# Two halves for the feature rows, gathered rows and indices of a feature-interaction kernel

## What was changed

`idx`, `emb` and `rep` get a second half, used by groups in turn, and `gathered` becomes two semaphores. GpSimd computes the indices of group g+3 at the second tile of group g instead of the last one, and issues nine of its gathers there (three per tile) and the tenth at the first tile of group g+1. SyncE's `next_group` is taken apart: `x0_of` (store, reload, copies) of group g+1 is issued behind `factors` of group g, and only `factors` waits for the pairs of the group before. The loops take two groups per turn. TensorE and VectorE read the half of their group and are otherwise as before.

```diff
 AHEAD = 2
-GATHERS_EARLY = 3
-GATHERS_AT = (3, 1, 3, 0)
+GATHERS_EARLY = 9
+INDEX_TILE = 1
...
-        idx = sb("idx", [ROW_PARTS, GATHERS], i32)
-        emb = sb("emb", [ROW_PARTS, GATHERS * D])
+        idx = sb("idx", [ROW_PARTS, 2, GATHERS], i32)
+        emb = sb("emb", [ROW_PARTS, 2, GATHERS * D])
...
-        rep = sb("rep", [REP_ROWS, COLS])
+        rep = sb("rep", [REP_ROWS, 2, COLS])
...
-            def factors(g):
-
-                sp.wait_ge(x0_loaded, (g + 1) * (16 * X0_LOADS))
+            def factors(g, half):
+
+                if not (isinstance(g, int) and g == 0):
+                    sp.wait_ge(pair_ready, g * BLOCKS)
+                sp.wait_ge(x0_loaded, g * (16 * X0_LOADS) + 16 * X0_LOADS)
...
-            def next_group(g, at_once):
-                sp.wait_ge(pair_ready, g * BLOCKS)
-                sp.wait_ge(x0t_mm, g)
-                store_rows(g)
-                load_x0(g, at_once)
-                factors(g)
-
-            next_group(1, at_once=True)
-            with sp.Fori(2, GROUPS) as g:
-                next_group(g, at_once=False)
+            def x0_of(g, half, at_once):
+
+                if not (isinstance(g, int) and g < 2):
+                    sp.wait_ge(x0t_mm, g - 1)
+                store_rows(g, half)
+                load_x0(g, half, at_once)
+
+            x0_of(0, 0, at_once=True)
+            factors(0, 0)
+
+            x0_of(1, 1, at_once=True)
+
+            with sp.Fori(1, GROUPS - 2, 2) as odd:
+                for g, half in ((odd, 1), (odd + 1, 0)):
+                    factors(g, half)
+                    x0_of(g + 1, 1 - half, at_once=False)
+            factors(GROUPS - 1, 1)
...
-            def index(g, first=False):
-
-                if not first:
-                    pool.wait_ge(gathered, g * (16 * GATHERS))
-                pool.tensor_tensor(idx[:, :], ids_all[:, bass.ds(g * GATHERS, GATHERS)], table_at[:, :],
+            def index(g, half):
+
+                if not (isinstance(g, int) and g < 2):
+                    pool.wait_ge(gathered[half], (g - half) * (8 * GATHERS))
+                pool.tensor_tensor(idx[:, half, :], ids_all[:, bass.ds(g * GATHERS, GATHERS)], table_at[:, :],
                                    ALU.add).then_inc(index_ready, 1)
                 pool.wait_ge(index_ready, g + 1)
-                if not first:
-                    pool.wait_ge(emb_stored, g * 16)
+                if not (isinstance(g, int) and g < 2):
+                    pool.wait_ge(emb_stored, (g - 1) * 16)
...
-            def group(g, first=False, gathers=True, early=True):
+            def group(g, half, first=False, gathers=True, early=True):
                 for s in range(TILES_PER_GROUP):
                     t = g * TILES_PER_GROUP + s
-                    if early and s == TILES_PER_GROUP - 1:
-                        index(g + AHEAD + 1)
+                    if early and s == INDEX_TILE:
+                        index(g + AHEAD + 1, 1 - half)
...
-                    if gathers:
-                        begin = GATHERS_EARLY + sum(GATHERS_AT[:s])
-                        for i in range(begin, begin + GATHERS_AT[s]):
-                            gather(i)
-                    if early and s == TILES_PER_GROUP - 1:
-                        for i in range(GATHERS_EARLY):
-                            gather(i)
+                    if gathers and s < INDEX_TILE:
+                        for i in range(GATHERS_EARLY, GATHERS):
+                            gather(i, half)
+                    if early and s >= INDEX_TILE:
+                        for i in range(3 * (s - INDEX_TILE), 3 * (s - INDEX_TILE) + 3):
+                            gather(i, 1 - half)
```

More of the change, by code:

```diff
@@ L173, in tower_program @@
         index_ready = sem("index_ready")
-        gathered = sem("gathered")
+        gathered = [sem(f"gathered{half}") for half in range(2)]
         emb_stored = sem("emb_stored")
@@ L240, in _, with store_rows, load_x0 @@
             emb_rows = emb_dram.rearrange("p (i d) -> (p i) d", d=D)
[L242 to L247, removed]
+            def store_rows(g, half):
+                sp.wait_ge(gathered[half], (g + 2 - half) * (8 * GATHERS))
+                sp.dma_start(emb_dram[bass.ds(g * ROW_PARTS, ROW_PARTS), :], emb[:, half, :]).then_inc(emb_stored, 16)
+            def load_x0(g, half, at_once):
                 sp.wait_ge(emb_stored, (g + 1) * 16)
@@ L254, in load_x0 @@
                     if row == 0 or at_once:
-                        sp.dma_start(rep[row:row + n, :].rearrange("f (b d) -> f b d", d=D), src[0:n]).then_inc(x0_loaded, 16)
+                        sp.dma_start(rep[row:row + n, half, :].rearrange("f (b d) -> f b d", d=D), src[0:n]).then_inc(x0_loaded, 16)
                     else:
                         if row == F:
-                            sp.wait_ge(x0_loaded, g * (16 * X0_LOADS) + 16)
-                        sp.dma_start(rep[row:row + n, :], rep[0:n, :]).then_inc(x0_loaded, 16)
-            def factors(g):
-                sp.wait_ge(x0_loaded, (g + 1) * (16 * X0_LOADS))
+                            sp.wait_ge(x0_loaded, (g + 1) * (16 * X0_LOADS) - 16 * (X0_LOADS - 1))
+                        sp.dma_start(rep[row:row + n, half, :], rep[0:n, half, :]).then_inc(x0_loaded, 16)
+            def factors(g, half):
+                if not (isinstance(g, int) and g == 0):
+                    sp.wait_ge(pair_ready, g * BLOCKS)
+                sp.wait_ge(x0_loaded, g * (16 * X0_LOADS) + 16 * X0_LOADS)
                 for i in range(COPIES):
                     row = -i * BLOCKS % F
-                    sp.dma_start(shared[i * F:(i + 1) * F, SECOND_SLOTS, :], rep[row:row + F, :]).then_inc(first_ready, 16)
+                    sp.dma_start(shared[i * F:(i + 1) * F, SECOND_SLOTS, :], rep[row:row + F, half, :]).then_inc(first_ready, 16)
                 for b in range(1, BLOCKS):
@@ L270, in factors @@
                     k = (b - 1) % SECOND_SLOTS
[L271 to L275, removed]
-            def next_group(g, at_once):
-                sp.wait_ge(pair_ready, g * BLOCKS)
-                sp.wait_ge(x0t_mm, g)
-                store_rows(g)
-                load_x0(g, at_once)
-                factors(g)
-            next_group(1, at_once=True)
-            with sp.Fori(2, GROUPS) as g:
-                next_group(g, at_once=False)
+                    sp.dma_start(second[:, k, :], rep[b:b + PAIRS, half, :]).then_inc(second_ready[k], 16)
+            def x0_of(g, half, at_once):
[11 more added lines that the diff above has]
+            factors(GROUPS - 1, 1)
             sp.wait_ge(pair_ready, GROUPS * BLOCKS)
@@ L306, in _, with gather @@
             pool.wait_ge(ids_loaded, 16 * 2)
-            def index(g, first=False):
-                if not first:
-                    pool.wait_ge(gathered, g * (16 * GATHERS))
-                pool.tensor_tensor(idx[:, :], ids_all[:, bass.ds(g * GATHERS, GATHERS)], table_at[:, :],
+            def index(g, half):
+                if not (isinstance(g, int) and g < 2):
+                    pool.wait_ge(gathered[half], (g - half) * (8 * GATHERS))
+                pool.tensor_tensor(idx[:, half, :], ids_all[:, bass.ds(g * GATHERS, GATHERS)], table_at[:, :],
                                    ALU.add).then_inc(index_ready, 1)
                 pool.wait_ge(index_ready, g + 1)
-                if not first:
-                    pool.wait_ge(emb_stored, g * 16)
-            def gather(i):
+                if not (isinstance(g, int) and g < 2):
+                    pool.wait_ge(emb_stored, (g - 1) * 16)
+            def gather(i, half):
                 pool.indirect_dma_start(
-                    out=emb[:, i * D:(i + 1) * D], out_offset=None, in_=table,
-                    in_offset=bass.IndirectOffsetOnAxis(ap=idx[:, i:i + 1], axis=0),
-                ).then_inc(gathered, 16)
+                    out=emb[:, half, i * D:(i + 1) * D], out_offset=None, in_=table,
+                    in_offset=bass.IndirectOffsetOnAxis(ap=idx[:, half, i:i + 1], axis=0),
+                ).then_inc(gathered[half], 16)
             def diagonal(t, slot, first):
@@ L345, in _ @@
             for g in range(AHEAD):
-                index(g, first=g == 0)
+                index(g, g)
                 for i in range(GATHERS):
-                    gather(i)
+                    gather(i, g)
             pool.wait_ge(small_loaded, 16 * SMALL_LOADS)
-            index(AHEAD)
+            index(AHEAD, 0)
             for i in range(GATHERS_EARLY):
-                gather(i)
-            def group(g, first=False, gathers=True, early=True):
+                gather(i, 0)
+            def group(g, half, first=False, gathers=True, early=True):
                 for s in range(TILES_PER_GROUP):
                     t = g * TILES_PER_GROUP + s
-                    if early and s == TILES_PER_GROUP - 1:
-                        index(g + AHEAD + 1)
+                    if early and s == INDEX_TILE:
```

(42 more changed lines are left out.)

## The program it belongs to

```python
e = jnp.stack([tbl_0[ids[:, 0]], ..., tbl_38[ids[:, 38]]], axis=1)   # (512, 39, 16)

def _cin_layer(X0, Xi, W, b):
    H = W.shape[0]
    F0_, Fi = (X0.shape[1], Xi.shape[1])
    Wr = W.reshape(H, F0_, Fi)
    return jnp.einsum('hjk,bjd,bkd->bhd', Wr, X0, Xi) + b[None, :, None]
X0 = embedded_features
Xi = X0
res = []
for W, b in Ws:                                  # three layers
    Xi = _cin_layer(X0, Xi, W, b)
    res.append(Xi.sum(axis=2))
z = jnp.concatenate(res, axis=1)
h = jnp.concatenate([z, dense_ctx], axis=1)
h = jnp.maximum(h @ W_top1 + b_top1, 0.0)
h = jnp.maximum(h @ W_top2 + b_top2, 0.0)
y = h @ W_top3
```

## The kernel as it stood

| what | value |
|---|---|
| time, median of three runs | 719.68 us |
| the profiled execution's own time / its span | 717.55 us / 715.4 us |
| TensorE busy (matmuls) | 658.0 us, 92% |
| VectorE busy | 522.3 us, 73% |
| ScalarE busy | 489.9 us, 68% |
| GpSimd busy | 341.0 us, 48% |
| DMA queue of GpSimd (gathers, folds) | 39.9% of 16 engines' span |
| DMA queue of SyncE | 19.2% of 16 engines' span |
| chain that ended last, by engine | PE 50%, DMA 30%, SPq 10%, DVE 5% |
| mean granted TensorE clock | 0.979 |

### One profiled run, no edit

The page is one execution under the profiler, slowest core; times in us unless marked ns, Lnnn a source line. Parts: engine busy times, 40 slices in busy tenths (PEclk is TensorE's granted clock), DMA queues, the critical chain, the costliest instruction groups (busy, mean ns, idle before and its releaser), DMA issues.

```text
span 715.4 us, 11988 instructions
## 1 busy us (share of the span) xinstructions
PE 658.0 (92%) x2516; PEld 467.7 (65%) x2516; DVE 522.3 (73%) x1478; ACT 489.9 (68%) x1692; POOL 341.0 (48%) x308
## 2 busy tenths in 40 slices
PE   0689999898989899998989898989989899999998
PEld 0257767676767677676767676767767676786383
DVE  0349787677778786877777687868787788897591
ACT  2147868586777768686857677786868677798183
POOL 6765656364564656554545546465545442121000
PEclk9899999999999999999999999999999999999999
DMA  7447676567475766757565647676575766658100
GB/s 213 76 88 163 128 168 109 140 109 168 88 157 117 157 130 123 170 103 171 95 159 101 156 100 158 130 139 152 99 169 94 168 112 150 149 116 227 34 1 0
DMA packets 61939, 91.01 MB, mean 127 GB/s; under 512 B 34598, under 2 KB 38547, under 8 KB 61670
## 3 DMA queue, kind: packets, MB, share of 16 engines
q0 software_dynamic: 14192, 51.02, 39.9%
q1 hardware_dynamic: 47734, 39.85, 19.2%
HBM read 10.59 MB, written 1.28 MB: 17 GB/s over the span
## 4 chain that ended last, share of the span: by engine, by line
PE 50%; DMA 30%; SPq 10%; DVE 5%; issue 2%; POOL 2%; ACT 1%; DVEq 0%; ACTq 0%
PE t_bank L421 10%; PE x_bank L389 10%; PE t_bank L423 10%; PE t_bank L422 10%; DMA shared<-rep 9%; DMA rep<-rep 8%; DMA rep<-emb_scratch 6%; SPq L266 5%; DMA emb_scratch<-emb 5%; SPq L259 4%; PE small_bank L406 3%; DVE pairs L647 3%; POOL emb L319 2%; DVE prod L665 2%; DMA prod<-prod 1%
## 5 line engine op out<-in xcount | busy, mean ns | idle before, releaser
L561 ACT ACTIVATE prod<-t_bank,x0t 128x128 f32<-128x128 f32 x1472 | 417.7, 376 | 120.3 <-PE t_bank L423 117.7
L665 DVE SCALAR_TENSOR_TENSOR prod<-t_bank,x0t,prod 128x128 f32<-128x128 f32 x1024 | 287.5, 343 | 70.1 <-PE t_bank L423 67.5
L421 PE MATMUL t_bank<-w_hi,x_hi 128*128 128x512 f32 (+1 forms) x640 | 312.4, 488 | 0.7 <-DVE x_lo L654 0.3
L422 PE MATMUL t_bank<-w_lo,x_hi 128*128 128x512 f32 (+1 forms) x640 | 250.4, 391 | 0.0
L423 PE MATMUL t_bank<-w_hi,x_lo 128*128 128x512 f32 (+1 forms) x640 | 250.0, 391 | 0.0
L319 POOL DMA_INDIRECT emb<-in_table,idx x160 | 202.3, 1264 | 51.0 <-issue 47.3
L329 POOL TENSOR_TENSOR diag<-x0t,mask 128x320 f32<-128x320 f32 x64 | 74.3, 1162 | 231.0 <-ACT prod L561 85.5
L421 PEld LDWEIGHTS t_bank<-w_hi,x_hi 128*128 128x128 f32 x640 | 122.1, 191 | 56.7 <-issue 29.0
L422 PEld LDWEIGHTS t_bank<-w_lo,x_hi 128*128 128x128 f32 x640 | 122.4, 191 | 48.3 <-issue 27.0
L389 PE MATMUL x_bank<-pairs,w_pair 117*128 117x512 f32 x224 | 116.7, 604 | 31.2 <-DVE pairs L647 31.2
L697 DVE TENSOR_TENSOR prod<-prod 128x768 f32<-128x768 f32 (+2 forms) x192 | 119.7, 624 | 27.5 <-DMA prod<-prod 27.3
(11 more groups left out here) (73 smaller groups left out, 246.7 us busy)
## 6 DMA issues: line engine op xcount, KB each, us to landing
prod<-prod POOLq DMA_DIRECT2D x63, 768.0 KB, 6.4
shared<-rep SPq DMA_DIRECT2D x96, 234.0 KB
shared<-rep SPq DMA_DIRECT2D x48, 78.0 KB
emb<-in_table,idx POOLq DMA_INDIRECT x160
G<-in_w SPq DMA_DIRECT2D x1, 2496.0 KB
rep<-rep SPq DMA_DIRECT2D x28, 78.0 KB
rep<-emb_scratch SPq DMA_DIRECT2D x20, 78.0 KB
prod<-in_w SPq DMA_DIRECT2D x1, 1536.0 KB, 7.5
```

The source lines that it names most:

```text
L421: pe.matmul(acc, hi, w1_hi[:, cols], start=True, stop=False)
L422: pe.matmul(acc, hi, w1_lo[:, cols], start=False, stop=False)
L561: last = act.activation(prod[:, s, SLOT[c] + u, :], t_bank[c % T_BANKS][:, u * H:(u + 1) * H], ACT.Copy, scale=x0t[:, s, j:j + 1])
L665: last = dve.scalar_tensor_tensor(unit, t_bank[c % T_BANKS][:, u * H:(u + 1) * H], x0t[:, s, j:j + 1], unit, ALU.mult, ALU.add)
```

## Measured

Faster: a run takes 6.4% less time than it did.

The changed kernel takes 672.73 us, the median of six runs (672.20 to 674.12); the kernel before took 721.08 us over its six (714.87 to 727.18). The ratio is 0.9362, with a 95% interval from 0.9334 to 0.9389: faster, by 6.1 to 6.7%. The profiled execution took 672.67 us with a span of 670.6 us.

The account below looks back on a forecast made before the run. The prediction took TensorE to set the pace in the steady loop, stopped once per group. From 719.68 us, a gain of 44 us less about 5 us given back by VectorE made 681 us, range 671 to 695.

Parts of the forecast that it names:

- The step on the stall: TensorE's one stop per group, at the group boundary, vanishes when store, reload and copies, 11.6 of 18.3 us, leave the chain.
- The step on the clock: On TensorE, the granted clock of 0.96 in groups after which it fell vanishes along with the stall.
- The gross gain: TensorE's groups go from 39.2 us to 36.2 us of work at clock 1.00: 3.0 us each, 44 over fifteen boundaries.
- what VectorE gives back: VectorE, already busy 14.59 of 16.00 us where TensorE doesn't stop, costs 0.3 us a group, about 5 us.
- The step on the transfers: Gathers and transfers stay the same in number, and GpSimd, busy 21 of 38 us, has room for them.
- The strongest way to the other side: VectorE and its fold waits pace tiles; 0.7 us lost in each of 60 keeps 718 us; within 2% had 0.08.

## Looking back

### Why the prediction was right, and where its sum was off

**The main cause.** Before, store, reload and copies of a group's feature rows began only when the last pair of the group before was formed, and TensorE ran out of matmuls behind them. A second half of the feature rows lets them run earlier. With that part of the change alone (one buffer for gathered rows and indices again, gathers timed to suit) the kernel took 677.79 us, against 718.55 for the kernel before and 672.73 for the whole change; with the whole change but that order undone it took 742.25 us. TensorE's waits for pairs in the loop went from 29.6 us to 0.9.

**The step on the stall** (one stall a group, which vanishes when 11.6 of 18.3 us leave the chain) was right. TensorE's idle time over fifteen boundaries went from 30.3 to 1.5 us.

**The step on the clock** (the slower groups vanish with the stall) was right. The loop's granted clock went from 0.98 to 1.00, and the 15.1 us by which TensorE's busy time fell belong to it in the main: in the kernel before the seven groups in which the clock fell took 40.1 us, the six others of the steady loop 38.4, so the clock cost about 12 us. In the kernel before, matmuls of 512 columns come at 0.23 us where the granted clock is 1.00, the level of 2.4 GHz, and at 0.43 after seven of the fourteen stalls, the level of 1.2 GHz. With eight throw-away matmuls put into each stall of the kernel before, the clock stayed at 1.00 and the time fell by 7.6 us (710.00 against 717.63), though the extra work overran the stalls. The page "TensorE: Matmul & The Clock Gate" of the Trainium skill, in its section "HAM oscillation — how this bites in real kernels", tells of a kernel whose waits for DMA drop the clock again and again; this trace agrees in kind, with 0.62 granted after a stall of 2.0 us.

**The gross gain** (3.0 us at each of fifteen boundaries, 44 us) was right in sum: the loop became 43.9 us shorter in the profiled executions, 2.9 us a boundary. Two small errors cancelled in it. TensorE's busy time of 36.2 us a group holds overlapping and late ends of matmuls, and a group without a gap takes 35.93 us. The Trainium skill, in "Trainium Kernel Development and Optimization", section "Performance Expectations", warns of matmul busy time as a measure; here the excess is 0.3 us a group. On the other side, the eight groups from which 39.2 us a group came are slower than the fifteen together, 38.85 us, among them a first one of 34.3.

**The term that was mis-sized is what VectorE gives back** (0.3 us a group, 5 us). Nothing was given back: VectorE is busy 30.50 of 35.93 us in a group that TensorE fills without a gap, and its waits for folds in the loop fell from 23.5 to 2.5 us. GpSimd, which builds the folds' transfers, no longer stops for the store of the rows that it is about to overwrite: 46.8 us of such waits ahead of its diagonal before, none after. The waits before and after, and GpSimd's before:

```profile
DVE prod L697 <- DMA prod<-prod: 23.5, 17, 1.9
```

```profile
DVE prod L703 <- DMA prod<-prod: 2.5, 3, 1.8
```

```profile
POOL diag L329 <- DMA emb_scratch<-emb: 46.8, 12, 4.3
```

With the order undone these waits of VectorE were 7.5 us over the span, and with GpSimd's wait for the store put in again 29.0. Yet a steady group has room even for them: with one buffer for gathered rows VectorE waited 18.6 us for folds in the last thirteen groups, and these took 467.66 us against 467.56 for the whole change. Of the 5 us between 677.79 and 672.73, 3.3 us are seen in the profiled executions, all in the first two groups.

The rest of the gap between 681 us and 672.73 comes in the main (2.1 us) from subtracting a gain read in one execution (717.55 us) from the median of others (719.68), and 0.9 us were gained outside the fifteen groups: in the profiled executions the gain is 717.55 - 672.67 = 44.9 us, in the medians of six runs 721.08 - 672.73 = 48.4.

**The step on the transfers** (the same in number, with room for them) was only half right, and it did no harm here. Transfers keep their number, but not their length: freed from its waits, GpSimd issues folds of 768 KB beside the reload of 78 KB, whose dependants then waited 5.0 us on average, where they had waited 2.3. So, in the group read, the copies ended 3.5 us after the last pair was formed, not at about the same time. The factor copies still had slack: the first began at 327.22, the pair that needs them was formed at 338.70. Without the new order the same collision is on the path. With the order undone, SyncE waited 6.3 us for each reload, and the kernel was 3.1% slower than before; with one wait more, which held the fold behind the store, it was 2.5 us and the kernel 2.4% faster than before. The Trainium skill says why two queues are no protection, in "DMA: Bandwidth & Descriptors", section "Issuing engines are not separate DMA queues": transfers started by different engines run on the same 16 DMA engines and interleave. These runs agree with it.

**The strongest way to the other side** (VectorE and its fold waits pace the tiles, 718 us) did not come about: TensorE runs without a gap from tile to tile. Its premise held in part, as the folds took longer, 7.1 us from issue to landing in the median against 6.4; they were waited for less all the same.

**Open.** How little would have had to leave the chain isn't known. With the store alone ahead the kernel took 709.81 us, but the last factor copy grew from 4.2 to 6.9 us there and ate what the store had saved. The kernel with the old order and the fold held behind the store, at 701.86 us, beats the kernel before, and the traces show where: its last factor copy took 3.55 us on average, not 4.12, its stalls were shorter by about as much (1.6 us, not 2.1), and the clock fell after two of them instead of seven. What shortened the copies was not tested.

### What to carry to other kernels

Price a double buffer by the stall of the engine that sets the pace, not by the length of what it takes off the chain: 11.6 us left the chain here, and each boundary gave 2.9, of which about 0.8 was clock rather than waiting. A wait that looks useless may space transfers: before taking it away, look which large transfer starts earlier and what small transfer on the critical chain it will share the DMA engines with. And take the floor of the pacing engine from a stretch without a gap, from start to start, rather than from its busy time.

### What the runs showed of the hardware that was not expected

It mattered which of two transfers was issued first. A reload of 78 KB kept its dependants waiting for 2.3 us on average in the kernel before, where in the group read a fold of 768 KB was issued 1.3 us behind it from another engine's queue (309.40 and 310.66), and for 6.3 us with the new order undone, where the fold was issued 1.2 us ahead of it (321.69 and 322.89). One added wait of GpSimd, for the store ahead of that reload, moved the whole kernel from 742.25 to 701.86 us.

TensorE's clock did not fall after every stall of about the same length: after 2.17 us of idling (to 326.13) the granted clock stayed at 1.00, after 1.99 us (to 364.41) it was 0.62 over the next 4.5 us. Counted over the loops, it fell after two of fifteen stalls of 1.0 to 1.8 us (old order, fold held behind the store), after seven of fourteen of 1.2 to 2.5 us (the kernel before), and after all twelve of 3.2 to 3.7 us (order undone).
